# Mixture-of-experts tail of a fused attention kernel: all row fetches issued before all row sends, block sums kept in their row buffers, expert sums moved among the last shared tiles

### What is the reference?

```python
x = x + tanh(g_xattn) * attention(layernorm(x), ctx)          # shortened
xf = layernorm(x).reshape(1024, 256)
scores = jax.nn.sigmoid(xf @ w_router)                        # 8 experts
top_vals, top_idx = jax.lax.top_k(scores, 2)
top_vals = top_vals / jnp.sum(top_vals, axis=-1, keepdims=True)
for e in range(n_experts):
    he = jax.nn.silu(xf @ w1[e]) * (xf @ w3[e])               # 176 wide
    out = out + combine[:, e:e + 1] * (he @ w2[e])
shared = jax.nn.silu(xf @ ws1) * (xf @ ws3) @ ws2             # 352 wide
x = x + tanh(g_ffn) * (out + shared)
```

### What was edited?

GpSimd issues all 23 fetches and then all 23 sends. ScalarE writes the sums of block b over the rows of block b, which TensorE has read by then, so that the four buffers yb and ScalarE's wait for their sends are gone. VectorE adds the expert sums of the first half between the shared tiles 4 and 5, and those of the second half after tile 5 and before the second half's shared sums (sums_out(1)), which were between them. The stores of the last two quarters wait for sums_out(1).

```diff
@@ sync
             for n in range(4):
-                sp.wait_ge(s["f_add"], 4 * n + 4)
+                if n < 2:
+                    sp.wait_ge(s["f_add"], 4 * n + 4)
+                else:
+                    sp.wait_ge(s["f_sum"], n + 1)
                 sp.dma_start(out.rearrange("(n p) d -> p n d", p=P)[:, 2 * n:2 * n + 2, :],
@@ scalar
             def block_out(b):
                 act.wait_ge(s["g_dn"], b + 1)
-                if b >= 4:
-                    act.wait_ge(st_y[b % 4], 16 * (b // 4))
-                copy(yb[b % 4], bank(6 + b % 2, H)).then_inc(s["g_y"], 1)
+                copy(xg[b], bank(6 + b % 2, H)).then_inc(s["g_y"], 1)
@@ vector
-                        dve.wait_ge(s["f_sum"], 2 if q < 2 else 4)
+                        dve.wait_ge(s["f_sum"], 2)
...
             hidden(3, 1)
             hidden_tails(3, 1)
             hidden(4, 0)
             hidden_tails(4, 0)
-            hidden(5, 1)
-            hidden_tails(5, 1)
             expert_sums(0)
             expert_sums(1)
-            sums_out(1)
+            hidden(5, 1)
+            hidden_tails(5, 1)
             expert_sums(2)
             expert_sums(3)
+            dve.wait_ge(s["f_add"], 4 * 4)
+            sums_out(1)
@@ gpsimd
             def send_sums(b):
                 pool.wait_ge(s["g_y"], b + 1)
-                PL.indirect_dma_start(sums_hbm[:, :], ..., yb[b % 4], None,
+                PL.indirect_dma_start(sums_hbm[:, :], ..., xg[b], None,
...
-            for b in range(AHEAD):
+            for b in range(BLOCKS):
                 fetch_rows(b)
             for b in range(BLOCKS):
-                if b + AHEAD < BLOCKS:
-                    fetch_rows(b + AHEAD)
                 send_sums(b)
```

More of the change, by code:

```diff
@@ L196, in build @@
         xg = [phi_flat[:, b * H:(b + 1) * H] for b in range(16)] + [block_cut(H) for b in range(16, BLOCKS)]
-        yb = [block_cut(H) for _ in range(4)]
         hb = [flat_sq[:, n * H:(n + 1) * H] for n in range(2)]
@@ L1475, in expert_sums @@
                         ins.then_inc(s["f_add"], 1)
+            hidden(3, 1)
+            hidden_tails(3, 1)
+            hidden(4, 0)
+            hidden_tails(4, 0)
             expert_sums(0)
             expert_sums(1)
-            sums_out(1)
+            hidden(5, 1)
+            hidden_tails(5, 1)
             expert_sums(2)
             expert_sums(3)
+            dve.wait_ge(s["f_add"], 4 * 4)
+            sums_out(1)
         @block.gpsimd
@@ L1576, in send_sums @@
                 pool.wait_ge(s["g_y"], b + 1)
-                PL.indirect_dma_start(sums_hbm[:, :], bass.IndirectOffsetOnAxis(ap=sum_to[:, b:b + 1], axis=0), yb[b % 4], None,
+                PL.indirect_dma_start(sums_hbm[:, :], bass.IndirectOffsetOnAxis(ap=sum_to[:, b:b + 1], axis=0), xg[b], None,
                                       bounds_check=2 * B * S - 1, oob_is_err=False).then_inc(st_y[b % 4], 16)
```

### What did one profiled run look like?

How to read it: one execution, slowest core, us unless ns; L and a number is a source line. 1 busy time by engine, 2 the same in 40 slices (tenths; PEclk the granted TensorE clock), 3 DMA queues, 4 the chain that set the end, 5 groups by cost and what they waited for, 6 DMA issues and landing times.

```text
span 580.9 us, 12572 instructions
## 1 busy us (share of the span) xinstructions
PE 501.3 (86%) x4333; PEld 399.0 (69%) x4333; DVE 454.5 (78%) x991; ACT 383.8 (66%) x1052; POOL 302.3 (52%) x346
## 2 busy tenths in 40 slices
PE   3978647999999999999999999999978872889892
PEld 3757645778888888888887887887766541556551
DVE  5967787788888888888888888988888668754436
ACT  2537767677877877887787787787675650665530
POOL 1111027565676666676666667567575203477730
PEclk9978787899999999999999999999998885799998
DMA  7625842210000000000000000000002301623324
GB/s 263 213 74 148 248 147 77 69 38 3 1 2 1 1 2 1 3 1 2 2 1 2 1 1 2 3 2 1 2 2 72 91 20 39 211 79 100 88 90 141
DMA packets 15502, 32.60 MB, mean 56 GB/s; under 512 B 2796, under 2 KB 8559, under 8 KB 15440
## 3 DMA queue, kind: packets, MB, share of 16 engines
q1 hardware_dynamic: 13232, 26.68, 14.9%
q0 software_dynamic: 2208, 5.12, 2.9%
HBM read 25.50 MB, written 5.11 MB: 53 GB/s over the span
## 4 chain that ended last, share of the span: by engine, by line
PE 65%; DVE 17%; ACT 4%; issue 4%; DMA 4%; POOL 4%; SPq 2%; DVEq 0%; ACTq 0%; POOLq 0%
PE ps L336 50%; PE ps L437 6%; PE ps L488 4%; PE ps L494 2%; DVE bn L995 1%; POOL sums L1577 1%; DMA plo<-rows,xn 1%; DVE var L1118 1%; DVE x_sb L1474 1%; DMA x_sb<-in_x 1%; DVE xn L1031 1%; DVE wlo L1042 1%; POOL rstd L1503 1%; DVE late L1045 1%; SPq L297 1%
## 5 line engine op out<-in xcount | busy, mean ns | idle before, releaser
L1518 POOL TENSOR_SCALAR late<-late,rinv 128x256 f32<-128x256 f32 x128 | 70.8, 565 | 86.3 <-DVE rinv L1159 86.3
L336 PE MATMUL ps<-whi,xq 128*128 128x128 f16 (+1 forms) x512 | 92.4, 248 | 1.4 <-DVE wlo L1042 1.1
L336 PE MATMUL ps<-wlo,xq 128*128 128x128 bf16 (+1 forms) x512 | 89.2, 248 | 0.0
L1509 POOL TENSOR_TENSOR qklo<-q,late 128x512 bf16<-128x512 f32 x64 | 74.1, 1158 | 20.7 <-DVE late L1139 20.7
L815 ACT ACTIVATE late<-ps,negmax 128x256 f32<-128x256 f32 x128 | 59.5, 470 | 37.2 <-DVE negmax L1151 37.2
L1503 POOL TENSOR_TENSOR rstd<-var,mhalf 128x10 f32<-128x10 f32 x32 | 64.7, 2020 | 27.5 <-DVE var L1122 27.5
L718 ACT ACTIVATE q<-ps,aff 128x512 f32<-128x512 f32 (+2 forms) x98 | 71.5, 730 | 9.9 <-PE ps L437 5.3
L336 PE MATMUL ps<-late,vuse 128*128 128x256 f32 x256 | 69.3, 399 | 1.4 <-ACT late L718 1.4
L437 PE MATMUL ps<-cst,xn 128*128 128x128 f32 x320 | 53.9, 286 | 11.3 <-DVE xn L1130 5.1
L336 PE MATMUL ps<-phi,catq 128*128 128x256 f16 x256 | 60.0, 279 | 2.3 <-DVE catq L1193 2.3
L336 PE MATMUL ps<-plo,catq 128*128 128x256 bf16 x256 | 60.0, 279 | 0.0
(11 more groups left out here) (203 smaller groups left out, 1341.6 us busy)
## 6 DMA issues: line engine op xcount, KB each, us to landing
ring<-in_wall SPq DMA_DIRECT2D x16, 512.0 KB, 4.3
ring<-in_ffn SPq DMA_DIRECT2D x11, 512.0 KB, 3.7
ring<-in_wp SPq DMA_DIRECT2D x8, 512.0 KB, 4.1
ring<-sums SPq DMA_DIRECT2D x8, 256.0 KB, 4.9
x_sb<-in_x SPq DMA_DIRECT2D x1, 1024.0 KB, 5.8
vxhi<-phi SPq DMA_DIRECT2D x8, 128.0 KB, 2.3
vxlo<-plo SPq DMA_DIRECT2D x8, 128.0 KB, 2.4
out<-x_sb SPq DMA_DIRECT2D x4, 256.0 KB, 2.1
```

Source lines behind the costliest of these rows:

```text
L336: return nc.tensor.matmul(o, lhsT, rhs, start=start, stop=stop, **k)
L1509: PL.tensor_tensor(qklo[:, cols], q32[:, cols], qk[:, cols], ALU.subtract).then_inc(s["qlo_done"], 1)
L1518: last = PL.tensor_scalar(prob[:, cols], prob[:, cols], rinv[:, n:n + 1], 1.0, ALU.mult, ALU.mult)
```

### How fast was the old version?

| | before |
|---|---|
| median of 3 runs | 580.45 us (579.94 to 583.57) |
| time of the profiled execution | 582.75 us |
| span of its profile | 580.9 us |
| busy: PE, DVE, ACT, POOL | 86%, 78%, 66%, 52% |
| 530 to 550 us: PE, DVE, ACT, POOL busy of 20.00 us | 17.30, 8.76, 10.56, 15.25 |
| 569.4 to 580.9 us: PE, DVE busy of 11.50 us | 1.48, 8.72 |
| fetches (q0, 16 into phi, 7 into plo): issue to landing, median | 3.3 us, 3.5 us |
| sends (23): issue to landing, median | 2.5 us |
| loads of the sums: 8 of 256 KB, issue to landing, median | 4.9 us |

### What was expected?

GpSimd's 2.6 us fetch-and-send pairs, making TensorE wait 4.3 us, and then VectorE's tail were taken to bound the kernel's end. 580.45 - 5 (blocks) - 2 (tail) = 573.5 us, 8 times in 10 between 570.0 and 578.0 us.

### Faster or slower?

The changed kernel took 574.02 us (median of 4 runs, 572.09 to 576.07) beside 580.78 us for the kernel before in the same runs. One of the 14 runs of the kernel before beside the first four experiments was a slow one, at 988.82 us: it stands in the median of 581.34 us, and the ratios leave it out. The profiled execution after has a span of 571.8 us against 580.9 us; that difference is 9.1 us, and 1.5 us of it were there before the change acts: the first fetch is issued at 486.68 us instead of 488.16 us. In the traces of all kernels run here that first fetch starts anywhere from 486.7 to 489.5 us, with the same code ahead of it.

The account below looks back on a forecast made before the run.

Parts of the forecast that it names:

- 5 us from the blocks: In the blocks, with all fetches first, no later block waits for rows: 4.3 us of TensorE waits and a little more.
- 2 us from the tail: In VectorE's tail, 3.50 us of expert sums move into the 2.18 us wait for tile 5; 2.2 us saved, counted as 2.
- 0.7 us put on top: In the blocks, a little for weight loads that stood behind TensorE's waits, added to 4.3 us to take 5 us.
- The sends don't hold the end: At the blocks' end, 23 sends at 1.31 us each are out by 551 us, before the last sums at about 552 us.
- The forecast's way to no gain: Fetches slow to near 1.9 us beside weight splits, sends end late, expert sums hold tile 5: about 580 us.

Follow-up runs that it names:

- the first four experiments: Each against the kernel before: block part alone, 575.01 us; tail part alone, 580.06 us; twelve fetches ahead, 576.18 us; all fetches first with four buffers, 588.32 us.

### Why the prediction held, and what was off in it

The forecast was 573.5 us, 7 us less: 5 us from the blocks and 2 us from the tail. Measured were 574.02 us (7.2 us less by the ratio, 95% interval 4.4 to 10.0 us) in one comparison and 572.39 us (8.6 us less, 5.6 to 11.7 us) in a second one. That the first lies so near the forecast is in part luck: in its trace the blocks gave 6.9 us instead of 5, and the tail 0.7 us instead of 2.

**Main cause.** GpSimd issued the row fetches too late. A fetch and a send in turn took 2.60 us, while TensorE can finish a block every 2.17 us. With all fetches issued first, the step from block 7 to block 20 (of blocks 0 to 22) fell from 2.67 to 2.17 us a block, 6.5 us over 13 blocks. The block part of the change alone (all fetches first, sums written over the row buffers, the old tail) took 575.01 us beside 581.34 us, 6.6 us less by the ratio. What matters is the lead, not the row buffers by themselves: with twelve fetches ahead instead of six, and nothing else changed, the kernel took 576.18 us, 5.5 us less, and TensorE no longer waited for rows.

**The blocks, forecast 5 us: right mechanism, too small.** The 5 us were the 4.3 us in which TensorE waited for fetched rows, and 0.7 us put on top. Over blocks 7 to 20 the step fell by 6.51 us. The list of waits counts only the time in which TensorE had nothing running, and rows that come late cost more than that. These are the matmuls around the transposes (L662 and L664) of one block's rows (TensorE's timeline), in the kernel before after a wait, and in the changed kernel:

```profile
541.62 0.27 PE L336 MATMUL ps<-whi,plo 128*128 x1
542.55 0.44 PE L662 MATMUL ps<-cst,plo 128*128 128x128 f32 x2 [0.66 <-DMA plo<-rows,xn]
542.83 0.31 PE L336 MATMUL ps<-whi,plo 128*128 x1
```

```profile
536.06 0.27 PE L338 MATMUL ps<-whi,plo 128*128 x1
536.17 0.38 PE L664 MATMUL ps<-cst,plo 128*128 128x128 f32 x2
536.39 0.31 PE L338 MATMUL ps<-whi,plo 128*128 x1
```

From the start of the matmul ahead of the transposes to the start of the one behind them it is 1.21 us before and 0.33 us after: 0.88 us for a wait that the list has as 0.66 us. In the stream the transposes start 0.16 us before the matmul ahead of them has ended, and after a wait this overlap is lost. Added up, the six listed waits cost 5.65 us by these starts, and two more pairs of transposes came late (0.55 and 0.60 us instead of 0.33 us) without any wait in the list; why those two were late is not shown. Over all 13 blocks these stretches take 10.44 us before and 4.27 us after, 6.2 us of the 6.51 us. The other matmuls did not get shorter: those of the products up and down are busy for 24.47 us in both. The Trainium skill, TensorE: Matmul & The Clock Gate, section Step-by-step: what each phase is for, says that in a stream the next matmul covers the drain of the one before; the trace agrees, with starts 0.16 us ahead of the recorded end in the stream and none after a wait, though the ends of matmuls in a profile are modelled and only their starts are measured.

**The sends don't hold the end: right for the blocks, with no margin behind them.** Forecast: the fetches out by about 520 us, and the sends out by 551 us, just before the last block's sums are ready at about 552 us. In the first trace of the changed kernel the last fetch ends at 520.1 us, and the last sums are ready at 549.24 us, sooner than forecast, so the last send comes after them, at 550.40 us: 1.1 us after the first product of tile 3 (the first shared tile behind the blocks), the distance it had before. In that one trace the chain that ended last does run through this send and the loads behind it, with the 1.04 us told next; in the second trace it does not.

**The tail, forecast 2 us: right in size, though one trace hid it.** The expert sums of the first half, 3.5 us, went into the 2.2 us in which VectorE waited for tile 5. The forecast had tile 5 late by 1.3 us for that; in the second trace of the changed kernel VectorE goes from tile 4's last instruction to tile 5's first in 4.03 us instead of 2.87 us, start to start, 1.2 us more. The new order of the tail alone, with the old blocks, took 1.7 us off (580.06 beside 581.34 us; interval 0.3 to 3.1 us), and from the first product of tile 3 to the end its trace has 21.4 us instead of 23.2 us. The first trace of the changed kernel had 22.5 us, with a wait of 1.04 us for a load of the sums. A second one had no such wait and 21.35 us. A kernel that loads token rows in place of the experts' sums, 3.4 us earlier and without waiting for the sends, had 21.3 us and the same time, 572.38 against 572.39 us. So the loads come just in time, and a late one costs up to about 1 us in a single execution.

**The forecast's way to no gain: half there, and harmless.** It was that fetches slow down beside weight splits (VectorE's instructions that write wlo), so that the sends end late and the expert sums hold tile 5. They do slow down. These are fetches and weight splits of the changed kernel in time order (GpSimd's and VectorE's timelines):

```profile
499.60 1.40 POOL L1572 DMA_INDIRECT phi<-rows,xn  x1 [0.30 <-issue]
501.31 1.74 POOL L1572 DMA_INDIRECT phi<-rows,xn  x1 [0.30 <-issue]
503.36 0.95 POOL L1572 DMA_INDIRECT phi<-rows,xn  x1 [0.30 <-issue]
...
505.86 1.90 POOL L1572 DMA_INDIRECT phi<-rows,xn  x1 [0.30 <-issue]
```

```profile
498.96 1.22 DVE L1257 TENSOR_TENSOR wlo<-ring,whi 128x1024 bf16<-128x1024 f32 x1 [0.52 <-ACT whi L720]
...
501.02 1.22 DVE L1257 TENSOR_TENSOR wlo<-ring,whi 128x1024 bf16<-128x1024 f32 x1
...
503.41 1.22 DVE L1257 TENSOR_TENSOR wlo<-ring,whi 128x1024 bf16<-128x1024 f32 x1 [0.27 <-ACT whi L720]
...
505.72 1.22 DVE L1257 TENSOR_TENSOR wlo<-ring,whi 128x1024 bf16<-128x1024 f32 x1 [0.17 <-ACT whi L720]
```

Five of the fetches from 499 us on take 1.40 to 1.90 us instead of 0.95 us, 3.3 us more in all. That was too little to matter: the fetches were still out at 520.1 us, and the sends caught up with the blocks. The second half of it, expert sums that hold tile 5, was seen at 1.04 us in one trace of the changed kernel and at none in another.

**What the row buffers are for.** They don't make a block faster. They let the sends wait: with all fetches first and the four old buffers, ScalarE stood 11.9 us for the first send to land before it could write the fifth block's sums, and the one run of that kernel took 588.32 us, slower than before. With twelve fetches ahead and four buffers, ScalarE waited 6.3 us for sends in six waits; blocks 7 to 20 took 29.6 us instead of the 28.2 us with the row buffers, and the gain was 5.5 us instead of 6.6 us.

### What carries over to other kernels?

When one engine issues both the input and the output transfers of a pipeline in turn, compare the time of a pair with the time of a block on the engine that computes. Here it was 2.60 against 2.17 us: the lead of six blocks ran out, and more lead brought most of the difference back. Outputs may wait only as long as they have buffers, so look there before the inputs are moved ahead: with four buffers, all fetches first cost a stall of 11.9 us. A wait in the profile can be worth more than its length, as here, where 4.3 us of listed waits cost 5.65 us from matmul start to matmul start; compare the starts around a wait with those around the same instructions where nothing waits. And a wait seen in one trace at the very margin should be looked for in a second trace before it is given a cause.

### What did the runs show of the hardware that was not expected?

In the changed kernel's first trace the issue of an indirect DMA on GpSimd ends late where a weight split on VectorE, which reads two operands from SBUF, is already running. The fetches that started at 499.60, 501.31 and 505.86 us, after a weight split (`wlo<-ring,whi`) had begun, ended 0.82, 0.81 and 0.82 us after the split's end; the one that began at 503.36 us, 0.05 us ahead of a split, took its usual 0.95 us. The Trainium skill, SBUF — State Buffer, section Who interferes with whom, says that a VectorE instruction with two SBUF inputs contends with a GpSimd instruction that reads SBUF, and that the first to issue keeps the other out; the trace agrees for a split that issues first, with 1.40, 1.74 and 1.90 us against 0.95 us, but it does not show a split kept out: the one that started at 503.41 us, just after a fetch, took its usual 1.22 us. No run was made to take the splits away, so the link stands on these starts and ends alone.
